# A graph network's first dense pass: two bias adds per step go from GpSimd to VectorE

## The chip, the cores and the metric

One NeuronCore of one Trainium2 chip runs the whole program. The metric is the device time in microseconds (us), the median of the runs. The engines have one queue each and run in parallel: PE (TensorE) does matmuls and transposes, DVE (VectorE) and ACT (ScalarE) elementwise work, POOL (GpSimd) elementwise work and indirect DMAs, SP (SyncE) only issues DMAs.

## The reference, cut to what matters

There are 50,000 nodes with 128 features and 12,500 edges. Four residual blocks follow each other, each on `relu(layernorm(x))`. A node without edges keeps nothing from the first block but its last bias and, from the second, its own product and bias:

```python
h = relu(layernorm(x)); x = x + gat(h, edges)     # 3 attention layers, ends in "+ b2"
h = relu(layernorm(x)); x = x + gcn(h, edges)     # self loops: h @ W1 / degree, ends in "+ b1"
h = relu(layernorm(x)); x = x + hops(h, edges)    # (h + edge terms) / 4
h = relu(layernorm(x)); x = x + gated(h, edges)   # 8 weights, softmax gates
```

## The kernel before

The program first treats every node as if it had no edges (the pass `dense_first`), then computes the nodes that edges touch and scatters their rows over those of the pass, and last applies the eight gated weights to all nodes (`dense_last`). The stages follow each other with a barrier between them. The change touches `dense_first` alone.

`dense_first` goes over the nodes in 79 steps of up to 640: a tile is 128 partitions x 5 nodes x 128 features (GT is 5), the last one has 16 partitions. Per tile it computes `xa = x + b2`, layer norm 0 on xa, `h1 = relu`, a transpose, `ps_y = h1 @ W1`; `xb = x + b1 + b2` (b12 is the sum of the two bias rows), `xb += ps_y`, layer norm 1 on xb, `h2 = relu`; `row = h2/4 + xb`, layer norm 2 on the row, relu into the row's second part, a transpose and the gate logits `ps_g`. The finished row is stored in `node_rows`.

This is pipelined in software. In step n each engine's code works on several tiles: stage(0) is tile n, stage(2) tile n-2, and so on; g0, g2, g3, g4 are these tiles. All buffers of a tile are threefold (DSLOTS is 3). The order on each engine is that of the code, and semaphores carry everything between engines. A layer norm is three visits of DVE and two of ACT: DVE takes the statistics (`ln_stats`, lines 638 to 643), ACT the square root (L1760), DVE the reciprocal and the product (`ln_scale`, L648 and L650, called by `scale`), ACT the five relus (L1766). The names ln0, ln1 and ln2 with a buffer number behind them (ln02 is norm 0, buffer 2) stand in the rows.

The order within a DVE step is: L1712 and statistics of norm 1 (g2), L1722 (g3), `scale(1)`, statistics of norm 2 (g3), statistics of norm 0 (g0), `scale(2)`, L1744 (g4), `scale(0)`. ACT's order is: copy of the transposed row (L1776, g4), root 1, copy of h1 transposed (L1782), relus 1, root 2, root 0, relus 2, relus 0.

Beside it, in every group of three steps (u = 0, 1, 2), the edges' records of one chunk are made: DVE writes indices at the start of step u=0 (L414), POOL gathers with eight indirect DMAs (L395), DVE makes the record at the end of step u=1 (`record_make`, lines 433 to 491), POOL scatters with eight indirect DMAs (L403, L405) in step u=2. In the kernel before, POOL also does the two adds of each step ahead of its records, xb of the tile before and xa of this one (L1678, L1685).

Of the kernel before, what the change touches and what calls it, by code (L numbers as in the profile page):

```python
# [14 lines left out]
ALU, ACT = mybir.AluOpType, mybir.ActivationFunctionType  # L15
D = 128
# [9 lines left out]
GT = 5  # L26
DSLOTS = 3
# [15 lines left out]
@contextmanager  # L43
def phase(nc, at, names, slots=(), each=SLOTS):

    one = {name: nc.alloc_semaphore(f"{at}_{name}") for name in names}
    many = {name: [nc.alloc_semaphore(f"{at}_{name}{u}") for u in range(each)] for name in slots}
    every = [*one.values(), *(h for hs in many.values() for h in hs)]
    s = type("Semaphores", (), {**one, **many, "by_name": one})()
    with ExitStack() as bufs:  # L50
        s.sb = lambda name, shape, dt=F32: bufs.enter_context(nc.sbuf_tensor(f"{at}_{name}", shape, dt))
        s.ps = lambda name, shape, dt=F32: bufs.enter_context(nc.psum_tensor(f"{at}_ps_{name}", shape, dt))
        with nc.Block() as block:
            yield block, s
    nc.clear_and_free_semaphores(every)
    nc.all_engine_barrier()
# [294 lines left out]
REC_NAMES = ["rec_ea", "rec_idx", "rec_info", "rec_arg", "rec_root", "rec_made", "rec_sent"]  # L351
# [13 lines left out]
def record_of(K, n, u):  # L365


    assert K.NCH == K.NGI - 1
    if isinstance(n, int) and not 0 < n // DSLOTS <= K.NCH:
        return None  # L370
    return (n - u - DSLOTS) // DSLOTS
# [135 lines left out]
def again_step(n):  # L507

    return not isinstance(n, int) or n >= DSLOTS
# [125 lines left out]
def ln_stats(nc, v, L, x, n):  # L635

    for t in range(n):
        nc.vector.bn_stats(L.st[0:x.shape[0], t, :], x[:, t, :])
    v.drain()
    for t in range(n):  # L640
        nc.vector.bn_aggr(L.mv[0:x.shape[0], t, :], L.st[0:x.shape[0], t, :])
    v.drain()
    nc.vector.tensor_scalar(L.var[0:x.shape[0], 0:n], L.mv[0:x.shape[0], 0:n, 1], EPS, None, ALU.add)


def ln_scale(nc, v, L, n, np_=P):

    nc.vector.reciprocal(L.rstd[0:np_, 0:n], L.sd[0:np_, 0:n])  # L648
    v.drain()
    nc.vector.scalar_tensor_tensor(out=L.shift[0:np_, 0:n], in0=L.mv[0:np_, 0:n, 0], scalar=-1.0,  # L650
                                   in1=L.rstd[0:np_, 0:n], op0=ALU.mult, op1=ALU.mult)
# [964 lines left out]
def uses(K, c, u):  # L1616

    return (c - u) // DSLOTS
# [7 lines left out]
def dense_first(nc, K, a):  # L1626
# [1 line left out]

    names = ["s_xa", "s_xb", "s_h2", "s_h1", "s_h3", "s_t1", "s_c1", "s_m1", "s_x2", "s_x3", "s_t3", "s_c3", "s_m3",
             "s_row", "s_b12"] + [f"s_{n}{j}" for n in ("var", "sd", "sc") for j in range(3)] + REC_NAMES
    with phase(nc, "first", names, ["ld", "st"], DSLOTS) as (block, s):
        var, sd, sc = ([s.by_name[f"s_{n}{j}"] for j in range(3)] for n in ("var", "sd", "sc"))
        x = [s.sb(f"x{u}", [D, GT, D]) for u in range(DSLOTS)]
        xa = [s.sb(f"xa{u}", [D, GT, D]) for u in range(DSLOTS)]
        xb = [s.sb(f"xb{u}", [D, GT, D]) for u in range(DSLOTS)]
        row = [s.sb(f"row{u}", [D, GT, ROW]) for u in range(DSLOTS)]
        R = record_bufs(s)
        b12 = s.sb("b12", [D, D])  # L1640
# [6 lines left out]
        @block.sync  # L1647
        def _(sp):
            def body(n, u, stage):
                if g := stage(0):  # L1650
                    c, w, q, at = g

                    if again_step(n):
                        sp.wait_ge(s.s_xb, c - DSLOTS + 1)
                    sp.dma_start(x[w][0:q], node_rows(K.x, q, at)).then_inc(s.ld[w], 16)
                if u == 0 and (r := record_of(K, n, u)) is not None:
                    record_load(sp, s, R, K, a, r)
                if g := stage(5):
                    c, w, q, at = g
                    sp.wait_ge(s.s_row, c + 1)  # L1660
                    sp.dma_start(node_rows(K.rows, q, at), row[w][0:q]).then_inc(s.st[w], 16)

            steps(sp, K, 5, body)
            for u in range(DSLOTS):
                sp.wait_ge(s.st[u], 16 * (K.NGI + (1 if K.REM and u == 0 else 0)))

        @block.gpsimd
        def _(gp):
            wide = lambda b, q: b[0:q, :].unsqueeze(1).to_broadcast((q, GT, D))
            gp.wait_ge(s.s_b12, 1)  # L1670

            def body(n, u, stage):
                if g := stage(1):

                    c, w, q, at = g
                    if again_step(c):
                        gp.wait_ge(s.s_x3, c - DSLOTS + 1)
                    nc.gpsimd.tensor_tensor(xb[w][0:q], x[w][0:q], wide(b12, q), ALU.add).then_inc(s.s_xb, 1)  # L1678
                if g := stage(0):

                    c, w, q, at = g
                    gp.wait_ge(s.ld[w], uses(K, c, w) * 16 + 16)
                    if again_step(n):
                        gp.wait_ge(s.s_h1, c - DSLOTS + 1)
                    nc.gpsimd.tensor_tensor(xa[w][0:q], x[w][0:q], wide(K.b2row, q), ALU.add).then_inc(s.s_xa, 1)  # L1685

                if u != 1 and (r := record_of(K, n, u)) is not None:
                    (record_gathers if u == 0 else record_scatters)(nc, gp, s, R, K, r)

            steps(gp, K, 1, body)  # L1690
            gp.wait_ge(s.rec_sent, K.NCH * (16 * 2 * T))

        @block.vector
        def _(v):
            nc.vector.tensor_tensor(b12[:], K.b1row[:], K.b2row[:], ALU.add).then_inc(s.s_b12, 1)

            def scale(j, g):
                if g:
                    c, w, q, at = g
                    v.wait_ge(sd[j], c + 1)  # L1700
                    ln_scale(nc, v, L[j][w], GT, q)
                    nc.vector.drain().then_inc(sc[j], 1)

            def body(n, u, stage):
                g0, g2, g3, g4 = (stage(d) for d in (0, 2, 3, 4))
                if u == 0 and (r := record_of(K, n, u)) is not None:
                    record_indices(nc, v, s, R, K, r)
                if g2:
                    c, w, q, at = g2
                    v.wait_ge(s.s_m1, c + 1)  # L1710
                    v.wait_ge(s.s_xb, c + 1)
                    nc.vector.tensor_tensor(xb[w][0:q], xb[w][0:q], ps_y[0:q, 0:GT, :], ALU.add)  # L1712
                    v.drain()

                    ln_stats(nc, v, L[1][w], xb[w][0:q], GT)
                    nc.vector.drain().then_inc(var[1], 1)
                if g3:
                    c, w, q, at = g3
                    v.wait_ge(s.s_h2, c + 1)

                    v.wait_ge(s.st[w], uses(K, c, w) * 16)
                    nc.vector.scalar_tensor_tensor(out=row[w][0:q, :, 0:D], in0=h2[0:q], scalar=0.25, in1=xb[w][0:q],  # L1722
                                                   op0=ALU.mult, op1=ALU.add)
                    nc.vector.drain().then_inc(s.s_x3, 1)
                scale(1, g2)
                if g3:
                    c, w, q, at = g3
                    if again_step(c):
                        v.wait_ge(s.s_h3, c - DSLOTS + 1)
                    ln_stats(nc, v, L[2][w], row[w][0:q, :, 0:D], GT)  # L1730
                    nc.vector.drain().then_inc(var[2], 1)
                if g0:
                    c, w, q, at = g0
                    v.wait_ge(s.s_xa, c + 1)

                    if again_step(n):
                        v.wait_ge(s.s_h1, c - DSLOTS + 1)
                    ln_stats(nc, v, L[0][w], xa[w][0:q], GT)
                    nc.vector.drain().then_inc(var[0], 1)
                scale(2, g3)  # L1740
                if g4:
                    c, w, q, at = g4
                    v.wait_ge(s.s_m3, c + 1)
                    nc.vector.tensor_tensor(row[w][0:q, :, 2 * D:ROW], ps_g[0:q],  # L1744
                                            K.bdrow[0:q, :].unsqueeze(1).to_broadcast((q, GT, HEADS)), ALU.add)
                    nc.vector.drain().then_inc(s.s_row, 1)
                scale(0, g0)

                if u == 1 and (r := record_of(K, n, u)) is not None:
                    record_make(nc, v, s, R, K, r)  # L1750

            steps(v, K, 4, body)
# [303 lines left out]
```

## Time and profile before

| | |
|---|---|
| median of 3 runs | 5564.79 us (5560.58 to 5570.27) |
| the profiled execution | 5579.56 us, its span 5577.6 us |
| `dense_first` within it | from 412 to 1546 us |
| mean granted TensorE clock | 0.70 of full speed |

The span is the time from the first to the last instruction in the profile. The rows below give times in us from its start. "Busy" counts instructions that compute; an engine that waits inside an instruction counts as busy too.

### The profile page before, as it was taken

The numbers are of one execution on the slowest core, as the hardware profiler recorded it, in microseconds if no ns is written. First come the engines' busy times: TensorE is split into PE (matmuls) and PEld (weight loads), VectorE is DVE, ScalarE is ACT, GpSimd is POOL, SyncE is SP. The second block draws the span as 40 slices with busy tenths as digits, with TensorE's granted clock in tenths as the row PEclk, the third lists the DMA queues.
The fourth block names the chain that finished last, engine by engine and source line by source line (L and its number), as shares of the span: only waits on it lengthen the run. The fifth ranks groups of instructions, "written<-read, shape, count | busy, mean of one in ns | idle before, by whom it ended". The sixth has DMA issues, their size and how long they took to land. (4 is left out here: it accounts for less than half of the span.)

```text
span 5577.6 us, 54547 instructions
## 1 busy us (share of the span) xinstructions
PE 3261.7 (58%) x10889; PEld 1795.3 (32%) x10894; DVE 3961.9 (71%) x13617; ACT 2262.3 (41%) x4484; POOL 2175.2 (39%) x2150
## 2 busy tenths in 40 slices
PE   4764444444537748758231444332333499999998
PEld 1224444444413424424121442221333233333332
DVE  5998888888837877778656454444655388888888
ACT  1335555555537734424264221001433244444443
POOL 3555555555416614234131425663777400000000
PEclk9995555555558868879555665555555699999999
DMA  2002222222223424233396983786333222222221
GB/s 102 1 14 62 77 77 77 70 78 76 68 56 100 107 52 61 55 45 68 59 213 140 212 179 78 84 80 93 85 95 98 72 70 73 73 68 72 70 73 47
DMA packets 595361, 457.33 MB, mean 82 GB/s; under 512 B 221275, under 2 KB 532941, under 8 KB 594674
## 3 DMA queue, kind: packets, MB, share of 16 engines
q1 hardware_dynamic: 531156, 332.15, 20.5%
q0 software_dynamic: 63872, 121.71, 14.5%
q14 instruction: 242, 1.98, 0.1%
q8 instruction: 91, 1.49, 0.1%
HBM read 244.45 MB, written 215.40 MB: 82 GB/s over the span
## 5 line engine op out<-in xcount | busy, mean ns | idle before, releaser
L1902 PE MATMUL last_ps_z<-k_w,last_at 128*128 128x512 f32 (+1 forms) x1580 | 882.0, 640 | 0.0
L1957 DVE SCALAR_TENSOR_TENSOR last_res<-last_z,last_gate,last_res 128x128 f32<-128x128 f32 x2765 | 775.5, 346 | 47.3 <-issue 3.0
L1925 ACT ACTIVATE last_z<-last_ps_z 128x1024 f32<-128x1024 f32 (+1 forms) x395 | 404.1, 1023 | 664.9 <-PE last_ps_z L1903 664.9
L1877 POOL DMA_DIRECT2D out<-last_res x79 | 42.7, 540 | 1114.5 <-DVEq L1960 1114.5
L749 POOL DMA_INDIRECT gat_g<-gat_out,gat_rec x200 | 214.2, 1071 | 446.6 <-DMA gat_rec<-records_d 397.9
L749 POOL DMA_INDIRECT gat_g<-in_x,gat_rec x200 | 208.3, 1041 | 257.0 <-DMA gat_rec<-records_d 201.7
L1811 PE MATMUL first_ps_t<-k_ident,first_row 128*128 128x128 f32 (+1 forms) x395 | 104.4, 430 | 343.9 <-ACTq L1768 343.9
L1903 PE MATMUL last_ps_z<-k_b3s,k_onesb 3*128 3x512 bf16 (+1 forms) x790 | 304.6, 386 | 0.0
L1902 PEld LDWEIGHTS last_ps_z<-k_w,last_at 128*128 128x128 f32 (+1 forms) x1580 | 234.3, 188 | 161.5 <-issue 161.5
L1903 PEld LDWEIGHTS last_ps_z<-k_b3s,k_onesb 3*128 3x128 bf16 (+1 forms) x790 | 71.8, 91 | 600.7 <-issue 600.7
L1341 POOL DMA_INDIRECT hop_g<-hop,hop_rec x200 | 198.3, 991 | 127.0 <-DMA hop_rec<-records_j 73.1
L1456 POOL DMA_INDIRECT gate_g<-hops_sum,gate_rec x200 | 193.5, 967 | 116.8 <-issue 60.3
L1445 POOL DMA_INDIRECT node_rows<-gate_row,gate_rec x200 | 212.2, 1061 | 61.0 <-issue 60.7
L1833 PE MATMUL first_ps_y<-k_w,first_ht 128*128 128x128 f32 (+1 forms) x790 | 196.4, 436 | 64.1 <-ACT first_ht L1782 64.1
L395 POOL DMA_INDIRECT first_recinf<-node_info,first_recidx x200 | 191.0, 955 | 80.4 <-issue 54.2
L1355 ACT COPY hop_orow<-hop_ps_o 128x512 f32<-128x512 f32 x75 | 43.9, 585 | 418.9 <-PE hop_ps_o L1370 418.9
L1818 PE MATMUL first_ps_t<-k_ident,first_h 128*128 128x128 f32 (+1 forms) x395 | 104.5, 430 | 179.2 <-ACTq L1768 179.2
L1478 PE MATMUL gate_ps_m<-k_ident,gate_msg 128*128 128x128 f32 x100 | 27.9, 435 | 304.1 <-DVEq L1572 304.1
L314 POOL TENSOR_SCALAR rank_ohpt_src<-rank_pbi_src,k_part 98x128 f32<-98x128 int32 x100 | 124.9, 1249 | 206.1 <-DVE rank_pbi_src L265 204.4
L403 POOL DMA_INDIRECT records_d<-first_rec,first_recpos x100 | 97.9, 979 | 263.4 <-DVEq L492 240.5
L1833 PEld LDWEIGHTS first_ps_y<-k_w,first_ht 128*128 128x128 f32 (+1 forms) x790 | 175.8, 329 | 68.2 <-ACT first_ht L1782 67.6
L1041 POOL DMA_INDIRECT msg_g<-gat_out,msg_rec x100 | 94.9, 949 | 260.1 <-DMA msg_rec<-records_d 236.6
(385 smaller groups left out, 9296.2 us busy)
## 6 DMA issues: line engine op xcount, KB each, us to landing
node_rows<-first_row SPq DMA_DIRECT2D x78, 660.0 KB, 3.5
last_row<-node_rows SPq DMA_DIRECT2D x78, 660.0 KB, 4.0
first_x<-in_x SPq DMA_DIRECT2D x78, 320.0 KB, 4.2
out<-last_res POOLq DMA_DIRECT2D x78, 320.0 KB, 2.4
gat_out<-gat_orow SPq DMA_DIRECT2D x75, 256.0 KB
hop<-hop_orow SPq DMA_DIRECT2D x50, 256.0 KB, 3.1
gat_rec<-records_d SPq DMA_DIRECT2D x75, 96.0 KB, 2.6
x_src<-gat_g SPq DMA_DIRECT2D x25, 256.0 KB, 2.6
```

The lines of the kernel that those rows point to most:

```text
L314: nc.gpsimd.tensor_scalar(ohpt[k, b][:], pbi[k, b][:], K.part[0:K.NP, :], None, ALU.is_equal).then_inc(s.by_name[f"down_{k}"], 1)
L395: nc.gpsimd.indirect_dma_start(R.inf[:, n, t, :], None, K.info[:, :], bass.IndirectOffsetOnAxis(ap=R.idx[:, n, t:t + 1], axis=0)).then_inc ...
L749: nc.gpsimd.indirect_dma_start(g[w][:, k * T + t, :], None, src[:, :], bass.IndirectOffsetOnAxis(ap=rec[w][:].bitcast(I32)[:, t, word:word ...
L1341: nc.gpsimd.indirect_dma_start(g[u][:, t, :], None, source[:, :], bass.IndirectOffsetOnAxis(ap=rec[u][:].bitcast(I32)[:, t, word:word + 1] ...
L1445: nc.gpsimd.indirect_dma_start(K.rows[:, :], bass.IndirectOffsetOnAxis(ap=rec[w][:].bitcast(I32)[:, t, word:word + 1], axis=0), row[w][:, ...
L1456: nc.gpsimd.indirect_dma_start(g[w][:, k * T + t, :], None, K.taba[:, :], bass.IndirectOffsetOnAxis(ap=rec[w][:].bitcast(I32)[:, t, word:w ...
L1818: last = nc.tensor.transpose(ps_t1[:, t, 0:q], h1[0:q, t, :], K.ident[0:q, 0:q])
L1833: last = nc.tensor.matmul(ps_y[0:q, t, :], ht1[:, t, 0:q], K.w1[:], start=True, stop=True)
L1902: nc.tensor.matmul(ps_z[b][0:q, hs, :], at_[w][:, t, 0:q], K.w3[:, hs, :], start=True, stop=False)
L1903: last = nc.tensor.matmul(ps_z[b][0:q, hs, :], K.onesb[0:3, 0:q], K.b3s[:, hs, :], start=False, stop=True)
L1925: nc.scalar.activation(z[w][0:q, t], ps_z[b][0:q], ACT.Relu).then_inc(s.zread[b], 1)
L1957: nc.vector.scalar_tensor_tensor(out=res[w][0:q, t, :], in0=z[w][0:q, t, k, :], scalar=gate[w][0:q, t, k:k + 1], in1=before, op0=ALU.mult, ...
```

## The change

```diff
         @block.gpsimd
         def _(gp):
-            wide = lambda b, q: b[0:q, :].unsqueeze(1).to_broadcast((q, GT, D))
-            gp.wait_ge(s.s_b12, 1)
-
-            def body(n, u, stage):
-                if g := stage(1):
-                    c, w, q, at = g
-                    if again_step(c):
-                        gp.wait_ge(s.s_x3, c - DSLOTS + 1)
-                    nc.gpsimd.tensor_tensor(xb[w][0:q], x[w][0:q], wide(b12, q), ALU.add).then_inc(s.s_xb, 1)
-                if g := stage(0):
-                    c, w, q, at = g
-                    gp.wait_ge(s.ld[w], uses(K, c, w) * 16 + 16)
-                    if again_step(n):
-                        gp.wait_ge(s.s_h1, c - DSLOTS + 1)
-                    nc.gpsimd.tensor_tensor(xa[w][0:q], x[w][0:q], wide(K.b2row, q), ALU.add).then_inc(s.s_xa, 1)
-
+            def body(n, u, stage):
                 if u != 1 and (r := record_of(K, n, u)) is not None:
...
         @block.vector
         def _(v):
-            nc.vector.tensor_tensor(b12[:], K.b1row[:], K.b2row[:], ALU.add).then_inc(s.s_b12, 1)
+            wide = lambda b, q: b[0:q, :].unsqueeze(1).to_broadcast((q, GT, D))
+            nc.vector.tensor_tensor(b12[:], K.b1row[:], K.b2row[:], ALU.add)
+            v.drain()
...
                     v.wait_ge(s.s_m1, c + 1)
-                    v.wait_ge(s.s_xb, c + 1)
                     nc.vector.tensor_tensor(xb[w][0:q], xb[w][0:q], ps_y[0:q, 0:GT, :], ALU.add)
...
                 if g0:
                     c, w, q, at = g0
-                    v.wait_ge(s.s_xa, c + 1)
-
+                    v.wait_ge(s.ld[w], uses(K, c, w) * 16 + 16)
                     if again_step(n):
                         v.wait_ge(s.s_h1, c - DSLOTS + 1)
+                    nc.vector.tensor_tensor(xa[w][0:q], x[w][0:q], wide(K.b2row, q), ALU.add)
+                    nc.vector.tensor_tensor(xb[w][0:q], x[w][0:q], wide(b12, q), ALU.add).then_inc(s.s_xb, 1)
+                    v.drain()
                     ln_stats(nc, v, L[0][w], xa[w][0:q], GT)
```

Line numbers move: L1712 of before is L1696 after, L1722 is L1706, L1744 is L1730; after the change L1721 and L1722 are the two new adds.

DVE's rows in the middle of a step before (the semaphores in brackets are named by their first owner; buffer numbers stand in the norm's names):

```order
L650 SCALAR_TENSOR_TENSOR first_ln12shift<-first_ln12mv,first_ln12rstd 128x5
L638 BN_STATS first_ln21st<-first_row 128x6 [waits const_s_z]
L638 BN_STATS first_ln21st<-first_row 128x6 x4
L641 BN_AGGR first_ln21mv<-first_ln21st 128x2 x5
L643 TENSOR_SCALAR first_ln21var<-first_ln21mv 128x5
L638 BN_STATS first_ln01st<-first_xa 128x6 [waits const_s_dma2,const_s_load]
L638 BN_STATS first_ln01st<-first_xa 128x6 x4
L641 BN_AGGR first_ln01mv<-first_ln01st 128x2 x5
```

The same place on DVE after the change:

```order
L650 SCALAR_TENSOR_TENSOR first_ln12shift<-first_ln12mv,first_ln12rstd 128x5
L638 BN_STATS first_ln21st<-first_row 128x6 [waits const_s_dma2]
L638 BN_STATS first_ln21st<-first_row 128x6 x4
L641 BN_AGGR first_ln21mv<-first_ln21st 128x2 x5
L643 TENSOR_SCALAR first_ln21var<-first_ln21mv 128x5
L1721 TENSOR_TENSOR first_xa<-first_x,k_b2row 128x640 [waits first_ld1]
L1722 TENSOR_TENSOR first_xb<-first_x,first_b 128x640
```

The two adds stand between the statistics of norm 2 and those of norm 0, in every step.

POOL's rows at the start of the pass, as a difference (- before, blank in both):

```order
 L395 DMA first_recinf<-node_info,first_recidx 128x4 [waits first_rec_idx]
 L395 DMA first_recinf<-node_info,first_recidx 128x4 x7
-L1678 TENSOR_TENSOR first_xb<-first_x,first_b 128x640 [waits rank_down_dst]
-L1685 TENSOR_TENSOR first_xa<-first_x,k_b2row 128x640 [waits const_s_dma2,first_ld1]
-L1678 TENSOR_TENSOR first_xb<-first_x,first_b 128x640 [waits rank_down_dst]
-L1685 TENSOR_TENSOR first_xa<-first_x,k_b2row 128x640 [waits const_s_dma2,first_ld2]
```

Only the indirect DMAs of the records are left on POOL.

## Rows read from the trace of the kernel before

**Rows 1.** The pass: us, busy PE, PEld, DVE, ACT, POOL; clock, DMA share, GB/s

```profile
412.00:1546.00 1134.00, 550.35 (x2370) 490.99 (x2370) 926.94 (x4394) 638.57 (x1606) 625.64 (x558) 0.50 0.24 74
```

**Rows 2.** Who waited for whom, 600 to 1500 us: us, times, longest

```profile
POOL records_d L403 <- DVEq L492: 202.1, 21, 9.8
ACT first_h L1766 <- DVEq L1702: 150.9, 103, 2.4
POOL first_xb L1678 <- DVEq L1724: 83.4, 21, 4.4
```

**Rows 3.** Groups on DVE, 411 to 1545 us: busy us, mean ns, idle before

```profile
L650 DVE SCALAR_TENSOR_TENSOR first_ln02shift<-first_ln02mv,first_ln02rstd 128x5 f32<-128x5 f32 x26 | 86.0, 3306 | 2.1
L650 DVE SCALAR_TENSOR_TENSOR first_ln00shift<-first_ln00mv,first_ln00rstd 128x5 f32<-128x5 f32 (+1 forms) x27 | 76.0, 2815 | 2.5 <-issue 0.4
L650 DVE SCALAR_TENSOR_TENSOR first_ln12shift<-first_ln12mv,first_ln12rstd 128x5 f32<-128x5 f32 x26 | 32.1, 1236 | 2.1
...
L643 DVE TENSOR_SCALAR first_ln12var<-first_ln12mv 128x5 f32<-128x5 f32 x26 | 6.5, 251 | 2.0
...
L650 DVE SCALAR_TENSOR_TENSOR first_ln11shift<-first_ln11mv,first_ln11rstd 128x5 f32<-128x5 f32 x26 | 5.5, 213 | 2.4 <-issue 0.4
...
L643 DVE TENSOR_SCALAR first_ln11var<-first_ln11mv 128x5 f32<-128x5 f32 x26 | 4.5, 172 | 2.0
...
L650 DVE SCALAR_TENSOR_TENSOR first_ln01shift<-first_ln01mv,first_ln01rstd 128x5 f32<-128x5 f32 x26 | 4.3, 166 | 2.1
```

**Rows 4.** Instructions in order of time, parts of 1000 to 1036 us: start, duration

```profile
1001.18 0.94 POOL L395 DMA_INDIRECT first_recinf<-node_info,first_recidx  x1 [0.30 <-issue]
1001.28 0.17 DVE L650 SCALAR_TENSOR_TENSOR first_ln20shift<-first_ln20mv,first_ln20rstd 128x5 f32<-128x5 f32 x1
...
1002.14 1.55 POOL L1678 TENSOR_TENSOR first_xb<-first_x,first_b 128x640 f32<-128x640 f32 x1
1002.15 3.06 DVE L650 SCALAR_TENSOR_TENSOR first_ln00shift<-first_ln00mv,first_ln00rstd 128x5 f32<-128x5 f32 x1
...
1003.64 1.54 POOL L1685 TENSOR_TENSOR first_xa<-first_x,k_b2row 128x640 f32<-128x640 f32 x1
...
1008.32 0.82 DVE L1722 SCALAR_TENSOR_TENSOR first_row<-first_h,first_xb 128x640 f32<-128x640 f32 x1 [0.19 <-issue]
...
1009.26 0.19 DVE L648 RECIPROCAL first_ln12rstd<-first_ln12sd 128x5 f32<-128x5 f32 x1
...
1031.26 3.63 DVE L650 SCALAR_TENSOR_TENSOR first_ln02shift<-first_ln02mv,first_ln02rstd 128x5 f32<-128x5 f32 x1
1031.83 1.55 POOL L1678 TENSOR_TENSOR first_xb<-first_x,first_b 128x640 f32<-128x640 f32 x1
...
1033.32 1.54 POOL L1685 TENSOR_TENSOR first_xa<-first_x,k_b2row 128x640 f32<-128x640 f32 x1
...
1035.01 0.17 DVE L414 CAST first_recidx<-k_col_src 128x4 int32<-128x4 f32 x1
...
1035.44 0.82 DVE L1712 TENSOR_TENSOR first_xb<-first_xb,first_ps_y 128x640 f32<-128x640 f32 x1 [0.19 <-issue]
```

**Rows 5.** DVE's L1722 (ns min/median/max), and landing of first_x<-in_x

```profile
L1722 DVE SCALAR_TENSOR_TENSOR first_row<-first_h,first_xb x79: 814/825/885, 437.6 to 1537.1; 128x640 f32<-128x640 f32 x78, 16x640 f32<-16x640 f32 x1
...
...
DMA to landing us min/median/max: 2.9/4.2/5.2
```

**Rows 6.** Line 650 in a later stage: ns min/median/max

```profile
L650 DVE SCALAR_TENSOR_TENSOR gat_lnshift<-gat_lnmv,gat_lnrstd x25: 167/168/169, 1665.8 to 1990.8; 128x8 f32<-128x8 f32 x25
```

**Rows 7.** Two DVE adds in a row, a later stage, in order of time

```profile
3099.96 0.69 DVE L1293 TENSOR_TENSOR upd_vv<-upd_vv,upd_g 128x512 f32<-128x512 f32 x1 [0.19 <-issue]
3100.57 1.22 DVE L1295 TENSOR_TENSOR upd_x<-upd_x,k_b1row 128x1024 f32<-128x1024 f32 x1
```

**Rows 8.** The pass's first and last steps, in order of time

```profile
414.83 1.53 POOL L1685 TENSOR_TENSOR first_xa<-first_x,k_b2row 128x640 f32<-128x640 f32 x1 [17.57 <-DMA first_x<-in_x]
...
1524.97 0.19 DVE L648 RECIPROCAL first_ln12rstd<-first_ln12sd 128x5 f32<-128x5 f32 x1 [0.47 <-ACT first_ln12sd L1760]
```

More of the change, by code:

```diff
@@ L1626, in dense_first @@
 def dense_first(nc, K, a):
-    names = ["s_xa", "s_xb", "s_h2", "s_h1", "s_h3", "s_t1", "s_c1", "s_m1", "s_x2", "s_x3", "s_t3", "s_c3", "s_m3",
-             "s_row", "s_b12"] + [f"s_{n}{j}" for n in ("var", "sd", "sc") for j in range(3)] + REC_NAMES
+    names = ["s_xb", "s_h2", "s_h1", "s_h3", "s_t1", "s_c1", "s_m1", "s_x2", "s_x3", "s_t3", "s_c3", "s_m3",
+             "s_row"] + [f"s_{n}{j}" for n in ("var", "sd", "sc") for j in range(3)] + REC_NAMES
     with phase(nc, "first", names, ["ld", "st"], DSLOTS) as (block, s):
```

## The prediction

> **What bounds the pass now.** I read the busy times of the pass first: in 1134 us DVE is busy for 927, every other engine for under 640 [rows 1]. A busy share is no proof, so the waits come next. Between 600 and 1500 us ACT and POOL wait for DVE, 151, 202 and 83 us [rows 2], and no wait of DVE comes near them; what is left in front of its instructions is 0.1 to 0.2 us [rows 4]. The pass takes 1134 us for 79 steps and its four closing ones, and POOL's records_d waits show 21 groups of three steps in 900 us [rows 2], 14.3 us a step. So DVE runs without a gap and its queue sets the length of the pass, and since a barrier closes it, of the program: a microsecond more or less on DVE counts in full.
>
> Then the groups on DVE, and here is what matters. Line 650 is a product of 128x5 numbers. On norm 0, buffer 1, it takes 166 ns, but on ln02 3306, on ln00 2815 and on ln12 1236 ns in the mean [rows 3]. The same line takes 167 to 169 ns in a later stage [rows 6]. The order of time shows why: the long one at 1002.15 begins as POOL's first add begins, at 1002.14, and ends at 1005.21; POOL's second add ends at 1003.64 + 1.54 = 1005.18. At 1031.26 it is the same: it ends at 1034.89, the second add at 1034.86 [rows 4]. An instruction with two SBUF inputs on DVE stands still until POOL's adds are through. DVE counts as busy and waits.
>
> **The Trainium skill** ("SBUF — State Buffer", section "SBUF: two separate sides") says that DVE and GpSimd share one port pair as an exclusive lock: whoever starts first holds it for the whole instruction, and a DVE instruction with two SBUF inputs needs it only against a GpSimd instruction that reads SBUF. The trace agrees, with 3.06 us for a product that takes 0.17 elsewhere.
>
> **What the change removes.** Both POOL adds go in all 79 steps. The stalled product loses: 86.0 + 76.0 + 32.1 + 5.5 us, less 105 instructions at 0.166 = 17.4, makes 182.2 us; the stalled statistic ln12var loses 26 x (251 - 172) ns = 2.1 us [rows 3]. Together **-184.3 us**. A lower bound would leave out the 2.1.
>
> L1712 waits for one semaphore less. A DVE instruction behind a drain with one wait starts 0.12 us after the end of the one before (1008.32 + 0.82 = 9.14 to 1009.26), with two waits 0.19 (L1712) [rows 4]: 78 x 0.07 = **-5.5 us**; at worst 0. The wait for xa becomes one for the load of x, with nothing saved.
>
> **What it adds.** Two adds of 128x640 per step with two SBUF inputs. The nearest row is L1722, same size, two SBUF inputs: 825 ns [rows 5]. Two adds in other sizes agree: 0.69 us for 512 elements and 1.22 for 1024 give 0.69 + 128 x 0.53/512 = 0.82. In a pair the second starts 0.61 us after a first of 0.69, so 0.08 before its end [rows 7]: the pair takes 0.82 + 0.74 = 1.56. The drain behind it costs the usual 0.08 (in the place of a gap that moves ahead of the first add). 79 x 1.64 = 129.6. In the very first step the adds lie where DVE waited for POOL's first add, 1.53 us long from when the load had landed [rows 8]: less 1.6, so **+128 us**.
>
> Would POOL's indirect DMAs, which stay, hold up these adds? The 79 instances of L1722 lie among them in two steps of three and reach 885 ns at most, 60 over the median [rows 5]; the product at 1001.28 starts 0.10 us into an indirect DMA and takes 0.17 [rows 4]. Bounds: 0 and 158 x 0.06 = 9.5 us. I take **+2**, nearer the median.
>
> **What becomes late next.** With the stall gone, DVE comes to `scale(1)` of the next step sooner, while ACT still does relus 2, relus 0 and a copy before root 1. The last steps of the pass show this without a stall: DVE stands idle for 0.47 us before L648, of which 0.12 is the usual gap, waiting for the root [rows 8]. That is 0.35, and 0.42 as L1712 comes 0.07 earlier. It applies after steps u=0 (26 or so): **+11 us**. After u=2 the two index casts lie in between, 1035.01 to 1035.44 [rows 4], 0.43 us, which cover it; after u=1 the record making does, some 5 us. If that cover failed, 26 x 0.42 = 11 more. Within a step the new adds come before the statistics of norm 0, so the roots 2 and 1 get 1.6 us more, and nothing else turns late.
>
> The load of x is moved from waiting for POOL's xb to waiting for DVE's. On SP it stands behind a row store that DVE's L1744 of step n-2 releases, and it lands after 5.2 us at most [rows 5], while its tile is used in the middle of step n: a whole step, over 11 us, lies between. POOL's queue gets shorter; its gathers take 10 us and have nearly two steps. Both at nothing.
>
> **Sum.** -184.3 - 5.5 + 128 + 2 + 11 = **-48.8 us**. A step goes from 14.3 to 13.7 us. Against the profiled execution this gives 5579.56 - 49 = 5531; that one is 15 us above the median of the runs, 5564.79, so for the median I say 5564.8 - 48.8 = **5516 us**.
>
> **Rivals.**
>
> *The indirect DMAs take the lock too.* That is what the page's rule would do if an indirect DMA counts as a GpSimd instruction that reads SBUF. In two steps of three (53) the adds fall into a stretch where such DMAs of 0.94 us follow each other; if each add waited for half of one, 106 x 0.47 = 50 us would eat the gain: 5566, no change. Against it speak the 885 ns and the 0.17 us above. 4%.
>
> *ScalarE's chain of hand-offs becomes the bound.* Its busy share, 56% [rows 1], speaks against it; for it speaks the wait in [rows 8]. If each of the 52 uncovered steps waited for 0.8 us more than I count, 42 us would be gone: 5558; half of that, 5537. 8%, most of it within the range.
>
> *The long products have another cause than POOL's adds* (slower). If something else held line 650, say the indirect DMAs ahead of the adds, the 182 us would stay and the adds come on top: 5564.8 + 128 + 2 - 5.5 = 5689. The trace gives it one point: at 1031.26 the product began 0.57 us before POOL's add is shown to begin. Against it: both ends agree within 0.03 us, twice, and later stages with such DMAs show none. It decides if more than a quarter of the stall (49 of 184 us) stays. 4%.
>
> That the change doesn't do what it says is excluded by the order of instructions: POOL has no add left.
>
> **Numbers.** The forecast has 84%. Its own bounds: without the wait for ACT and without the 2 us, -62, so 5503; with the second cover gone (+11) and the adds at 885 ns (+7.5), -30, so 5535. The runs spread by about 5 us either way: **5499 to 5540**. A difference under 0.2% (11 us) can't be told from none for this kernel. Faster holds the forecast and most of the second rival: 0.92; same 0.04; slower 0.04.
>
> **What would show it.** In the profile after: line 650 at 166 ns in all nine groups; the new adds at 0.82 us, 1.56 a pair; L648 of norm 1 waiting for ACT's root about 26 times, 0.4 us each; the pass some 49 us shorter, and all later stages unchanged. The prediction would be wrong if line 650 stays long in places, if the adds take over 0.9 us, or if DVE starts to wait for ACT or for the load of x in every step.

## The result and the profile after

The change makes the kernel faster: 5524.34 us in the median of 4 runs (5520.58 to 5525.92) against 5564.19 (5560.58 to 5570.27), a ratio of 0.9926 [0.9909, 0.9943], 39.9 us less. A second series of the changed kernel, told below, gives 0.9911 [0.9898, 0.9925], 49.4 us. The prediction said 5516, which is 48.8 us less than before, with a range of 5499 to 5540.

The pass itself is the better measure: what follows it took from 4003.9 to 4027.0 us in the profiled executions of the twelve series told here, though its code is the same in all. Taken from DVE's first instruction in it to DVE's first one of the next stage, it lasted from 411.9 to 1550.6 us before, 1138.7 us, and from 413.5 to 1502.5 after, 1089.0 us: 49.7 us less. The busy times of the pass after the change, with the columns of [rows 1]:

```profile
413.50:1502.50 1089.00, 550.14 (x2370) 490.79 (x2370) 867.51 (x4553) 629.39 (x1606) 407.02 (x400) 0.50 0.25 77
```

DVE computes for 867.5 us in place of 926.9, although it has 158 instructions more (the row's 4553 counts the first one of the next stage too), and POOL for 407 in place of 626. PE and ACT do what they did. The groups on DVE in this stretch, with the columns of [rows 3], say where DVE's time went:

```profile
L1721 DVE TENSOR_TENSOR first_xa<-first_x,k_b2row 128x640 f32<-128x640 f32 (+1 forms) x79 | 65.3, 826 | 18.2 <-issue 14.8 <-DMA first_x<-in_x 3.1
...
L1696 DVE TENSOR_TENSOR first_xb<-first_xb,first_ps_y 128x640 f32<-128x640 f32 (+1 forms) x79 | 64.8, 821 | 12.7 <-PE first_ps_y L1819 2.8 <-issue 0.9
L1722 DVE TENSOR_TENSOR first_xb<-first_x,first_b 128x640 f32<-128x640 f32 (+1 forms) x79 | 64.4, 816 | 0.0
...
L643 DVE TENSOR_SCALAR first_ln00var<-first_ln00mv 128x5 f32<-128x5 f32 (+1 forms) x27 | 7.8, 289 | 2.2 <-issue 0.2
L643 DVE TENSOR_SCALAR first_ln02var<-first_ln02mv 128x5 f32<-128x5 f32 x26 | 5.8, 223 | 2.2 <-issue 0.2
...
L648 DVE RECIPROCAL first_ln11rstd<-first_ln11sd 128x5 f32<-128x5 f32 x26 | 5.0, 191 | 4.4 <-ACT first_ln11sd L1746 4.3
L648 DVE RECIPROCAL first_ln12rstd<-first_ln12sd 128x5 f32<-128x5 f32 x26 | 5.0, 191 | 12.9 <-ACT first_ln12sd L1746 12.9
...
L650 DVE SCALAR_TENSOR_TENSOR first_ln00shift<-first_ln00mv,first_ln00rstd 128x5 f32<-128x5 f32 (+1 forms) x27 | 4.5, 166 | 2.2
...
L650 DVE SCALAR_TENSOR_TENSOR first_ln02shift<-first_ln02mv,first_ln02rstd 128x5 f32<-128x5 f32 x26 | 4.3, 166 | 2.1
L650 DVE SCALAR_TENSOR_TENSOR first_ln12shift<-first_ln12mv,first_ln12rstd 128x5 f32<-128x5 f32 x26 | 4.3, 166 | 2.1
```

The product of line 650 takes 166 ns on ln00, ln02 and ln12, which stood at 2815, 3306 and 1236 [rows 3], and so it does on the other six. The adds take 826 and 816 ns. New in the idle column is the root of ln12, 12.9 us in 26 times, and of ln11, 4.4 us. The order of time shows a step's two adds among POOL's indirect DMAs:

```profile
1004.30 0.97 POOL L405 DMA_INDIRECT records_j<-first_recj,first_recpos  x1 [0.30 <-issue]
1004.51 0.82 DVE L1721 TENSOR_TENSOR first_xa<-first_x,k_b2row 128x640 f32<-128x640 f32 x1 [0.19 <-issue]
1005.25 0.81 DVE L1722 TENSOR_TENSOR first_xb<-first_x,first_b 128x640 f32<-128x640 f32 x1
1005.57 1.33 POOL L403 DMA_INDIRECT records_d<-first_rec,first_recpos  x1 [0.30 <-issue]
...
1012.97 0.82 DVE L1706 SCALAR_TENSOR_TENSOR first_row<-first_h,first_xb 128x640 f32<-128x640 f32 x1 [0.19 <-issue]
1013.07 1.54 POOL L395 DMA_INDIRECT first_recinf<-node_info,first_recidx  x1 [0.30 <-issue]
...
1019.24 0.94 POOL L395 DMA_INDIRECT first_recinf<-node_info,first_recidx  x1 [0.30 <-issue]
...
1019.87 0.31 DVE L643 TENSOR_SCALAR first_ln00var<-first_ln00mv 128x5 f32<-128x5 f32 x1
```

The adds aren't held up. POOL is: where its indirect DMA begins while DVE runs an add or the row's product, 128x640 with two SBUF inputs each, it takes 1.33 or 1.54 us in these rows, and 1.16 to 1.57 in 54 places of the pass. Of the other 346, one takes 1.23 us and the rest 0.94 to 1.00. The waits between 600 and 1450 us, with the columns of [rows 2]:

```profile
POOL records_d L403 <- DVEq L492: 394.9, 21, 19.4
...
DVE first_ln12rstd L648 <- ACT first_ln12sd L1746: 9.9, 21, 0.8
```

POOL now waits up to 19.4 us for DVE's records and has all the time it needs. DVE's own waits for another engine are these 9.9 us and 3.5 for the root of ln11, in 850: DVE is the bound as before.

### The profile page after: what moved, and what is told of

The parts are those of the page before. It is cut to its first block and busy times, and to the rows that moved or that the text cites. A ratio compares the mean times of both kernels' runs of the same rounds, so it can differ in the third digit from the quotient of the medians.

```text
span 5523.8 us, 54471 instructions
## 1 busy us (share of the span) xinstructions
PE 3272.7 (59%) x10889; PEld 1797.8 (33%) x10894; DVE 3901.8 (71%) x13775; ACT 2253.0 (41%) x4484; POOL 1967.8 (36%) x1992
## 5 line engine op out<-in xcount | busy, mean ns | idle before, releaser
L1797 PEld LDWEIGHTS first_ps_t<-k_ident,first_row 128*128 128x128 f32 (+1 forms) x395 | 73.0, 219 | 412.7 <-ACTq L1754 412.7
```

What stands on the lines that cost most here:

```text
L1797: last = nc.tensor.transpose(ps_t3[:, t, 0:q], row[w][0:q, t, D:2 * D], K.ident[0:q, 0:q])
```

## Experiments

Each was run beside the kernel before on the same chip. "Pass" means the stretch as measured above. Experiments 1 to 5 ask what the stall and the adds are, 6 to 10 where the adds belong.

**1. The change once more**, five rounds, no edit.

> The changed kernel as it is, timed in more rounds. My theory: the pass over all nodes is the only place that changes, and it lost 49 to 50 us in the profile, so a tighter interval should come to lie around 0.9911 (50 us). The rival, that something after the pass gives back about 10 us in the executions without a profile, expects 0.9925 to 0.993 again (40 us).

Measured: 5516.71 us (5511.31 to 5519.43), ratio 0.9911 [0.9898, 0.9925]; pass 1088.9 us. The pass repeats within 0.1 us, while what follows it took 4021.3 us of the span in the first profile of the changed kernel and 4014.2 in this one. So the rival isn't borne out. The first comparison fell 10 us short of the pass's gain; a spread of 7 us between two executions of the same later stages could make up most of that, which isn't shown.

**2. Two idle adds on POOL.** The change, and POOL does two adds per step again, at the old place behind the old waits, from a constant buffer into one that nobody reads.

```diff
                 if g := stage(0):
                     c, w, q, at = g
                     gp.wait_ge(s.ld[w], uses(K, c, w) * 16 + 16)
...
+                    nc.gpsimd.tensor_tensor(dy[1][0:q], dz[0:q], wide(K.b2row, q), ALU.add)
```

> The changed kernel, and POOL does two adds of 128x640 per step beside it, with the waits of the kernel before, from a constant buffer into one that nobody reads. No other engine waits for them. If POOL's adds block DVE instructions with two SBUF inputs, line 650 or one of DVE's adds is long again in two or three steps of three, and the pass is 100 to 185 us longer than after the change. If the 182 us had another cause (waiting for data, the indirect DMAs), the pass stays within 10 us of the changed kernel's.

Measured: 5694.05 us, ratio 1.0231 [1.0212, 1.0250]; pass 1268 us, 179 more than after the change. DVE's busy time rises from 867.5 to 1050.3 us with the same instructions. Its groups from 411 to 1680 us, and two places in the order of time:

```profile
L643 DVE TENSOR_SCALAR first_ln00var<-first_ln00mv 128x5 f32<-128x5 f32 (+1 forms) x27 | 82.7, 3062 | 2.2 <-issue 0.2
L650 DVE SCALAR_TENSOR_TENSOR first_ln22shift<-first_ln22mv,first_ln22rstd 128x5 f32<-128x5 f32 x26 | 54.6, 2101 | 2.2 <-issue 0.4
L643 DVE TENSOR_SCALAR first_ln02var<-first_ln02mv 128x5 f32<-128x5 f32 x26 | 34.2, 1314 | 2.1 <-issue 0.2
L650 DVE SCALAR_TENSOR_TENSOR first_ln12shift<-first_ln12mv,first_ln12rstd 128x5 f32<-128x5 f32 x26 | 23.5, 906 | 2.1
```

```profile
1008.93 3.45 DVE L643 TENSOR_SCALAR first_ln02var<-first_ln02mv 128x5 f32<-128x5 f32 x1
1009.31 1.55 POOL L1679 TENSOR_TENSOR first_dy<-first_dz,k_b2row 128x640 f32<-128x640 f32 x1
1010.79 1.54 POOL L1685 TENSOR_TENSOR first_dy<-first_dz,k_b2row 128x640 f32<-128x640 f32 x1
...
1034.57 1.54 POOL L1685 TENSOR_TENSOR first_dy<-first_dz,k_b2row 128x640 f32<-128x640 f32 x1
1034.75 1.07 DVE L638 BATCH_NORM_STATS2 first_ln21st<-first_row 128x6 f32<-128x128 f32 x5
```

POOL's adds alone bring the stall back: with ln00's 8.7 and ln11's 5.4 us of line 650 these groups make 209.1 us. Unheld, the 53 instructions of line 643 at 0.172 and the 105 of line 650 at 0.166 would take 26.5, so 182.6 us are stall, about as much as the 184.3 worked out for the kernel before. It has moved to another instruction, line 643, which has a single SBUF input. What decides is which instruction is next on DVE when POOL begins. The statistics of line 638, at 1034.75, run under a POOL add in their usual 1.07 us.

**3. Two idle memsets on POOL**, at the same place.

```diff
-                    nc.gpsimd.tensor_tensor(dy[1][0:q], dz[0:q], wide(K.b2row, q), ALU.add)
+                    nc.gpsimd.memset(dy[1][0:q], 0.0)
```

> As the run before it, but POOL's two adds are memsets of the same 128x640, which read nothing in SBUF. If a POOL instruction blocks DVE's two-input instructions only when it reads SBUF, as the Trainium skill's page SBUF - State Buffer has it, line 650 stays at 166 ns and the pass stays as after the change. If any POOL instruction that writes SBUF blocks them, line 650 is longer by up to the length of two memsets.

Measured: 5545.60 us, ratio 0.9962 [0.9952, 0.9972]; pass 1117.5 us, 28.5 more than after the change.

```profile
1014.56 1.61 DVE L643 TENSOR_SCALAR first_ln02var<-first_ln02mv 128x5 f32<-128x5 f32 x1
1014.92 0.65 POOL L1679 MEMSET first_dy<- 128x640 f32 x1
1015.50 0.64 POOL L1685 MEMSET first_dy<- 128x640 f32 x1
...
1035.09 0.63 POOL L1679 MEMSET first_dy<- 128x640 f32 x1 [5.65 <-DVEq L1725]
...
1035.55 0.17 DVE L650 SCALAR_TENSOR_TENSOR first_ln12shift<-first_ln12mv,first_ln12rstd 128x5 f32<-128x5 f32 x1
```

Line 650, with two SBUF inputs, passes a memset in 0.17 us, while line 643 stands still until both memsets are through: 1014.56 + 1.61 = 1016.17, and the second ends at 1016.14. In the mean line 643 takes 753 and 748 ns on ln00 and ln02, against 289 and 223 after the change: 27 x 0.464 + 26 x 0.525 = 26.2 of the 28.5 us. The expectation came true for line 650, and not in that the pass would stay as it was. So there are two ways to be held. The product of line 650 waits for POOL's adds, which read SBUF, and not for its memsets. This is the rule of the Trainium skill ("SBUF — State Buffer", section "Who interferes with whom"): two SBUF inputs contend with a GpSimd instruction that reads SBUF, not with one that only writes it; and the same section counts `tensor_scalar` among those that can take both ports, where their operands allow it, and then contend with either. The times agree with both, 0.17 and 1.61 us; whether line 643 took both ports isn't seen in a trace.

**4. No bias adds at all.** The change with both adds left out, so neither b1 nor b2 is added in the pass.

```diff
-                    nc.vector.tensor_tensor(xa[w][0:q], x[w][0:q], wide(K.b2row, q), ALU.add)
-                    nc.vector.tensor_tensor(xb[w][0:q], x[w][0:q], wide(b12, q), ALU.add).then_inc(s.s_xb, 1)
-                    v.drain()
-                    ln_stats(nc, v, L[0][w], xa[w][0:q], GT)
+                    ln_stats(nc, v, L[0][w], x[w][0:q], GT)
```

> Leaves out both bias adds of the pass (norm 0 and its relus read x itself, and xb becomes x + ps_y): the outputs lack the two biases there. It prices the two adds on DVE alone. My theory: 1.64 us a step are gone, 128 us in all, the pass lasts some 956 us where it lasted about 1084 after the change, the wait for ACT's root stays at 0.3 to 0.5 us after steps u=0. The rival, that DVE is no longer the bound without them, expects DVE to wait for ACT in each step and the gain to be 60 to 100 us only.

Measured: 5387.24 us, ratio 0.9680 [0.9662, 0.9697]; pass 959.1 us. The adds cost 129.8 us on DVE, and the wait for the root of ln12 is still there, 12.6 us. Against the kernel before the pass is 179.6 us shorter, which is the stall and one wait less, less the new wait for the root: 184.3 + 5.1 - 9.8 = 179.6. These terms are those of the changed kernel, so agreement to the tenth is luck.

**5. One add on each engine.** xa on DVE, xb on POOL ahead of its records, as before the change. The cut shows the line that moves, against the kernel after.

```diff
-                    nc.vector.tensor_tensor(xb[w][0:q], x[w][0:q], wide(b12, q), ALU.add).then_inc(s.s_xb, 1)
+                    nc.gpsimd.tensor_tensor(xb[w][0:q], x[w][0:q], wide(b12, q), ALU.add).then_inc(s.s_xb, 1)
```

> Half of the change: xa is added by DVE, xb by POOL with its old wait. DVE has 79 x 0.9 us, so 71 us, more than in the kernel before; POOL's add holds line 650 (or line 643) for half as long as the pair did, 1.5 to 1.8 us in two steps of three and 1.1 in the third, some 110 us in place of 182. Sum about zero: 5560 to 5590 us. If the stall were an all-or-nothing matter of timing, it would stay at 180 (5635) or vanish (5450).

Measured: 5563.17 us, ratio 1.0000 [0.9990, 1.0011]; pass 1137.8 us. Half a change brings nothing: DVE gets one add of 0.82 us and keeps a stall. Line 650 still takes 1273, 1099 and 1025 ns in the mean on ln20, ln02 and ln12. In all, 94 us of stall are left on line 650 and 14 on line 643 of ln00 and ln02, the 110 that were expected.

**6. The kernel before with its adds placed.** Both adds stay on POOL. xa is released by DVE's last instruction on xb, so that it can run under the statistics of norm 1, and xb by `scale(1)`, so that it can run under those of norm 2; the indirect DMAs go between and behind.

```diff
-                    nc.vector.tensor_tensor(xb[w][0:q], xb[w][0:q], ps_y[0:q, 0:GT, :], ALU.add)
+                    nc.vector.tensor_tensor(xb[w][0:q], xb[w][0:q], ps_y[0:q, 0:GT, :], ALU.add).then_inc(s.s_trig, 1)
...
+                    if n >= 2:
+                        gp.wait_ge(sc[1], n - 1)
                     nc.gpsimd.tensor_tensor(xb[w][0:q], x[w][0:q], wide(b12, q), ALU.add).then_inc(s.s_xb, 1)
```

> The kernel before with both adds on POOL, only released elsewhere: xa by DVE's L1712 of the same step (under the statistics of norm 1), xb by the scale of norm 1 (under the statistics of norm 2), two indirect DMAs between them and six behind. The six DMAs reach into the next step and delay its first add by some 3 us in two steps of three, where it then meets line 650 for about 1.1 us. My theory: of 182 us of stall some 60 stay, so about 5440 us, faster than the change. The rival, that the length of the stall is fixed by the work on POOL and not by what runs beside it, expects 5560.

Measured: 5494.17 us (5491.93 to 5497.00), ratio 0.9876 [0.9860, 0.9893]; pass 1064.8 us. That is faster than the change, with no add moved to DVE, but it misses its expectation by 54 us. The rival, a stall of fixed length, falls all the same. Of stall, 44.5 us are left on the row's product, L1747 (109.7 less the 65.2 of L1706 after the change), 38 on line 643 (ln20 and ln11, 47.3 less 9.2), 7 more on its ln22, and 12 on line 650 (ln12). Its group, and one such place:

```profile
L1747 DVE SCALAR_TENSOR_TENSOR first_row<-first_h,first_xb 128x640 f32<-128x640 f32 (+1 forms) x79 | 109.7, 1389 | 15.8 <-issue 15.8
```

```profile
1037.42 0.97 POOL L1689 DMA_INDIRECT records_j<-first_recj,first_recpos  x1 [0.30 <-issue]
...
1037.83 2.83 DVE L1747 SCALAR_TENSOR_TENSOR first_row<-first_h,first_xb 128x640 f32<-128x640 f32 x1 [0.19 <-issue]
1038.42 1.55 POOL L1700 TENSOR_TENSOR first_xa<-first_x,k_b2row 128x640 f32<-128x640 f32 x1
```

The add came late here because indirect DMAs stood ahead of it in POOL's queue, and so it missed the statistics and met the product. A place is only as good as the queue in front of it.

**7. b1 added by TensorE.** The change, with one add less: PE opens ps_y with a product of a row of ones and b1, and L1696 adds ps_y to xa.

```diff
+                    nc.tensor.matmul(ps_y[0:q, 0:4, :], ones1[:, 0:q], b1w[:], start=True, stop=True)
...
-                    nc.vector.tensor_tensor(xb[w][0:q], xb[w][0:q], ps_y[0:q, 0:GT, :], ALU.add)
+                    nc.vector.tensor_tensor(xb[w][0:q], xa[w][0:q], ps_y[0:q, 0:GT, :], ALU.add)
```

> The changed kernel with one of DVE's two adds gone: the Wl bias of the second block is added by TensorE, as a product of a row of ones and the bias row that opens the sum in ps_y, and xb becomes xa + ps_y. If DVE's queue alone sets the pass, 79 x 0.74 us, so 58 us, are gone: the pass lasts 1031 us where the changed kernel took 1089, and the time is some 5458 us. If TensorE's two extra matmuls a step delay ps_y and DVE waits for it, the gain is under 30 us.

Measured: 5473.68 us (5467.33 to 5475.42), ratio 0.9837 [0.9821, 0.9854]; pass 1043.1 us. It brings 46 us where one add is worth 58: the roots of norms 2 and 0 come late, for which DVE waits 11 us more than after the change. The reading, put to the test in 9 and 10, is that the f32 product takes 2.07 us on PE and ACT's copy of h1 transposed waits behind it.

**8. The same, and xa on POOL under the statistics.** The indirect DMAs are spread over more steps.

```diff
+                    if c >= 2:
+                        gp.wait_ge(s.s_trig, c - 1)
+                    nc.gpsimd.tensor_tensor(xa[w][0:q], x[w][0:q], wide(K.b2row, q), ALU.add).then_inc(s.s_xa, 1)
```

> No bias add on DVE at all: TensorE adds one bias as in the run before it, and POOL adds the other, but released by DVE's L1712 so that it runs under the statistics of norm 1, whose instructions have one SBUF input; the indirect DMAs of a record are spread over more steps. If it is only POOL's adds beside two-input (and two-port) instructions that cost, this lasts as long as the kernel without any add (5387 us), or up to 10 us longer. If POOL's adds block DVE whatever runs on it, line 638 or 641 becomes long by 1.5 us a step and the time is about 5500.

Measured: 5466.65 us (5456.29 to 5469.95), ratio 0.9829 [0.9813, 0.9846]; pass 1038.6 us. It misses its 5387 to 5397 us by 70. DVE has no bias add left and computes for 742.2 us, and its statistics aren't held under POOL's add (0.28 us on line 638, 0.16 on line 641, in the mean), so the rival falls too. But DVE waits for ACT, on ln21 (23.6 us) and on:

```profile
L648 DVE RECIPROCAL first_ln20rstd<-first_ln20sd 128x5 f32<-128x5 f32 (+1 forms) x27 | 5.1, 190 | 31.3 <-ACT first_ln20sd L1784 31.3
...
L648 DVE RECIPROCAL first_ln22rstd<-first_ln22sd 128x5 f32<-128x5 f32 x26 | 5.0, 190 | 29.6 <-ACT first_ln22sd L1784 29.6
```

```profile
1019.16 1.54 POOL L1703 TENSOR_TENSOR first_xa<-first_x,k_b2row 128x640 f32<-128x640 f32 x1 [2.29 <-DVE first_xb L1736]
1020.22 0.44 DVE L641 BATCH_NORM_AGGREGATE first_ln11mv<-first_ln11st 128x2 f32<-128x6 f32 x5
1020.74 0.17 DVE L643 TENSOR_SCALAR first_ln11var<-first_ln11mv 128x5 f32<-128x5 f32 x1
...
1021.00 2.07 PE L1842 MATMUL first_ps_y<-first_b1w,first_ones 1*128 1x512 f32 x2 [0.69 <-DVEq L1740]
...
1024.79 0.69 ACT L1806 COPY first_ht<-first_ps_t 128x640 f32<-128x640 f32 x1 [2.75 <-PE first_ps_t L1847]
```

The add ends at 1020.70, and line 643 starts at 1020.74 and isn't held. The two bias products take PE from 1021.00 to 1023.50, the copy waits 2.75 us for the transposes behind them, and the roots stand behind the copy.

**9 and 10. The bias product in bf16 and early.** b1 is split into three bf16 rows that sum to it, which a product with a matrix of ones adds; it is issued ahead of the step's transposes. Narrower product and earlier place were not tried apart. 9 is the kernel of 8 with this, 10 that of 7.

```diff
+                    pe.wait_ge(s.s_trig, c)
+                    nc.tensor.matmul(ps_y[0:q, 0:4, :], K.onesb[:, 0:q], b1w[:], start=True, stop=True)
...
-                    nc.tensor.matmul(ps_y[0:q, 0:4, :], ones1[:, 0:q], b1w[:], start=True, stop=True)
```

> The placed version of before (xa added by GpSimd, released by VectorE's last op on xb so that it runs under bn_stats; b1 by TensorE) with the bias product in bf16 (b1 as three bf16 parts that sum to it) and issued ahead of the transposes. My theory (the fp32 bias product of 2.07 us, in front of ScalarE's copies, was what made the roots late): no add on VectorE, no stall, the pass 965 to 975 us and the time 5395 to 5405. Rival (ScalarE's chain is the bound whatever TensorE does): L648 goes on waiting for the roots of norm 2 about 1 us a step, and the time stays at 5440 to 5466.

> The change, with b1 added by a bf16 product on TensorE that is issued early, and one VectorE add a step. If the fp32 bias product was the cause of the 12 us missing in the fold before, the pass is 58 us shorter than after the change, about 1031 us, and the time 5458 to 5462. Rival (ScalarE's chain binds): no change against that fold, about 5474, with L648 of norms 1 and 2 waiting for the roots as there.

Measured: 9 takes 5391.24 us (5386.93 to 5401.73), ratio 0.9700 [0.9677, 0.9723], pass 966.6 us; 10 takes 5456.76 us (5454.96 to 5457.97), ratio 0.9811 [0.9790, 0.9832], pass 1032.3 us. Both passes are what the theory of the slow bias product said, the times 4 and 1 us below it, and the rival, by which ACT's chain binds in any case, falls. Of 9:

```profile
1023.64 0.61 PE L1842 MATMUL first_ps_y<-first_b1w,k_onesb 128*128 128x512 bf16 x1 [2.15 <-DVE first_xb L1743]
...
1024.32 1.53 POOL L1703 TENSOR_TENSOR first_xa<-first_x,k_b2row 128x640 f32<-128x640 f32 x1 [1.44 <-DMA first_x<-in_x]
...
1025.35 0.53 DVE L643 TENSOR_SCALAR first_ln12var<-first_ln12mv 128x5 f32<-128x5 f32 x1
```

The product takes 0.61 us in place of 2.07, and DVE's wait for the root of ln20 falls from 31.3 to 4.5 us. The granted clock of the pass is 0.52 in both, against 0.50 in 7 and 8; PE's transposes of h1 gain little by it, 426 ns in the mean in 9 in place of 430 in 8. A little stall is left, 12 us on ln12var, where the load of x landed late and POOL's add with it. Kernel 9 does every add of the reference and its pass is within 8 us of the kernel of experiment 4, which has none.

## Why the prediction was right

- **The stall, -184.3 us.** Right. Line 650 is at 166 ns in all nine groups and ln12var at 171 ns. Experiment 2 shows its cause: POOL's two adds alone make 182.6 us of stall. The third rival, by which the indirect DMAs held the products, is excluded, since these are all still there. The point that spoke for it, a product that begins 0.57 us before the add that holds it, is real; see the last section.
- **One wait less, -5.5 us.** The idle time before L1696 is 12.7 us. The same column for L1712 was 17.8 before, so the term measures -5.1.
- **The adds, +128 us.** Right: 826 and 816 ns, the second 0.74 us after the first. Experiment 4 gives 129.8 us for all that they bring.
- **POOL's indirect DMAs, +2 us.** Right in size, and wrong in place. The adds aren't held, 840 ns at most. What is held is line 643 of norm 0, where it meets these DMAs: (289 - 172) x 27 + (223 - 172) x 26 ns = 4.5 us. Before the change the same line stood at 219, 211 and 201 ns on ln00, ln01 and ln02, which makes 3.0, and the prediction's stall doesn't count it; so 1.5 us are new. So the first rival, at 50 us, is out: the two do meet, but it is POOL's DMA that is held, up to 1.57 us in place of 0.94, and POOL has the time.
- **The wait for ACT's root, +11 us.** Right: 12.9 + 4.4 us for ln12 and ln11, less 52 usual gaps of 0.12, is 11.0 us; on ln12 (always a step after u=0) it is 9.8. The second rival, a longer wait in all steps, didn't come; of the kernels here only 7 and 8 have it, where PE does more.
- **Later stages.** Their DVE work is the same, 2687.7 and 2689.0 us. The pass came out 49.7 us shorter where the sum said 48.8.
- **From the pass to the median.** The sum was taken from 5564.79 and gave 5516; the first series gave 5524.34, the second 5516.71. That the second comes within 1 us is luck, as the series differ by 8. As far as their two profiled executions show, the difference lies outside the pass, in stages that the change doesn't touch.

## What to carry to other kernels

When a tiny instruction on DVE takes microseconds, look at what POOL runs until it ends: if both ends agree, DVE is held, and its busy share hides it. Moving POOL's work to DVE pays as long as it is less than the stall, here 130 against 184 us, but three and a half times as much (172 us of the pass in experiment 9, against 49.7) came from taking both adds off DVE: one to PE, the other left on POOL, but run while DVE is at instructions that it doesn't hold (here the statistics, 1.5 us a time), with nothing in POOL's queue ahead of it. And before handing an add to PE, see what waits behind it: the bias product in f32 and late cost 11 us of the pass more than in bf16 and early with one add left on DVE, and 72 with none, seen as DVE's waits for ACT, the engine behind PE.

## What the runs showed of the hardware

- A POOL instruction that only writes (a memset) doesn't hold a DVE product with two SBUF inputs (0.17 us), but it holds a 128x5 `tensor_scalar` with one (1.61 us).
- Where an indirect DMA stands right ahead of POOL's add, line 650 is held from before the add's recorded start. It begins 0.57 us ahead at 1031.26 [rows 4], and would be through in 0.17. The DMAs by themselves don't hold it (168 ns at most in the pass after the change, which has them too). With no DMA right ahead, in experiment 6, it begins 0.27 to 0.34 us before an add nine times and takes its 0.17. So the order of the recorded starts doesn't say who holds whom; the ends do. What POOL does in that time isn't shown.
- An indirect DMA on POOL takes 1.16 to 1.57 us in place of 0.94 to 1.00 when it begins while DVE runs an instruction of 128x640 with two SBUF inputs. The other way round, such a DVE add takes 0.84 us at most in this pass, and up to 0.90 in experiments 5 and 7, in place of 0.82. Line 643, with one input, can be held to the DMA's end: 0.31 us in the rows above (1019.87 + 0.31 = 1020.18 = 1019.24 + 0.94), 0.34 at most in this pass and 0.42 in experiment 4, in place of 0.17.
- A pair of f32 products 1x512 takes 2.07 us on PE at the granted clock of this stage, 0.50 of full speed (1.2 GHz), the bf16 product of 128x512 takes 0.61.
